# Expert numbers unpacked by division in PE's straight code, and adapter loads put first in the last stage

**Profile.** How to read it: one execution, slowest core, us unless ns; L and a number is a source line. 1 busy time by engine, 2 the same in 40 slices (tenths; PEclk the granted TensorE clock), 3 DMA queues, 4 the chain that set the end, 5 groups by cost and what they waited for, 6 DMA issues and landing times.

```text
span 1747.2 us, 32849 instructions
## 1 busy us (share of the span) xinstructions
PE 1679.0 (96%) x11482; PEld 1425.9 (82%) x11483; DVE 806.1 (46%) x1449; ACT 665.8 (38%) x1212; POOL 365.7 (21%) x267
## 2 busy tenths in 40 slices
PE   6998989898999999999999999999999999999999
PEld 5876767677888888887888888788889999898988
DVE  5675665754333333333677777611112332333332
ACT  5675666654333333333555554512122211111110
POOL 0111101012121232123334334321212221111110
PEclk9999999999999999999999999999999999999999
DMA  8674655642232323234443443243436544323231
GB/s 303 242 284 176 209 194 193 234 169 92 96 116 99 107 99 119 97 108 118 138 131 108 126 150 110 99 167 123 166 127 146 133 104 111 106 94 111 88 119 53
DMA packets 154150, 243.04 MB, mean 139 GB/s; under 512 B 84060, under 2 KB 100444, under 8 KB 153572
## 3 DMA queue, kind: packets, MB, share of 16 engines
q1 hardware_dynamic: 144868, 233.75, 41.1%
q10 hardware_dynamic: 9216, 8.39, 1.4%
HBM read 178.90 MB, written 63.20 MB: 139 GB/s over the span
## 4 chain that ended last, share of the span: by engine, by line
PE 85%; DVE 4%; issue 4%; DMA 3%; ACT 3%; SPq 1%; ACTq 0%; DVEq 0%
PE acc L777 51%; PE acc L652 12%; PE wps L777 6%; DVE wc L1133 2%; PE xps L887 2%; PE xps L762 2%; DMA la_raw<-in_L_cond_lora_A_w 2%; PE xps L870 2%; PE xps L751 2%; PE xps L709 2%; PE wps L684 2%; PE xps L627 1%; DVE c_sum L1161 1%; DMA wc_raw<-in_L_cond_weight 1%; SPq L462 1%
## 5 line engine op out<-in xcount | busy, mean ns | idle before, releaser
L777 PE MATMUL acc<-w_hi,act_hi 128*128 128x512 f32 (+1 forms) x1280 | 498.8, 390 | 2.6 <-DVE w_lo L1176 1.8
L777 PE MATMUL acc<-w_lo,act_hi 128*128 128x512 f32 (+1 forms) x1280 | 488.3, 382 | 0.0
L777 PE MATMUL acc<-w_hi,act_lo 128*128 128x512 f32 (+1 forms) x1280 | 488.3, 381 | 0.0
L1394 POOL TENSOR_TENSOR act_lo<-act_raw,act_hi 128x1024 fp32r<-128x1024 f32 x92 | 232.0, 2522 | 798.2 <-ACT act_hi L986 798.2
L777 PEld LDWEIGHTS acc<-w_hi,act_hi 128*128 128x128 f32 x1280 | 240.8, 188 | 50.1 <-issue 3.2
L652 PE MATMUL acc<-wc,x_st 128*128 x1024 | 259.6, 407 | 21.6 <-DVE c_sum L1161 9.5
L777 PEld LDWEIGHTS acc<-w_hi,act_lo 128*128 128x128 f32 x1280 | 240.5, 188 | 45.9
L777 PEld LDWEIGHTS acc<-w_lo,act_hi 128*128 128x128 f32 x1280 | 241.1, 188 | 42.2
L652 PEld LDWEIGHTS acc<-wc,x_st 128*128 128x128 f32 x1024 | 193.1, 193 | 74.0 <-issue 35.0
L1227 DVE TENSOR_SCALAR nat<-acc 128x512 f32<-128x512 f32 x64 | 44.3, 692 | 245.8 <-PE acc L777 245.8
L986 ACT ACTIVATE act_hi<-act_raw 128x1024 fp32r<-128x1024 f32 x92 | 98.5, 1071 | 67.7 <-PE wps L848 67.0
(11 more groups left out here) (145 smaller groups left out, 2229.6 us busy)
## 6 DMA issues: line engine op xcount, KB each, us to landing
wc_raw<-in_L_cond_weight SPq DMA_DIRECT2D x64, 512.0 KB, 6.2
x_tr<-xT_d SPq DMA_DIRECT2D x48, 512.0 KB, 3.3
act_raw<-cT_d SPq DMA_DIRECT2D x48, 512.0 KB, 4.1
gl_st<-g_d SPq DMA_DIRECT2D x64, 136.5 KB, 2.8
x_in<-in_x SPq DMA_DIRECT2D x16, 512.0 KB, 3.8
xT_d<-x_tr SPq DMA_DIRECT2D x16, 512.0 KB, 3.6
cT_d<-cT_sb ACTq DMA_DIRECT2D x64, 128.0 KB, 2.6
w_raw<-in_L_attn_w_qkv SPq DMA_DIRECT2D x16, 512.0 KB
```

Source lines behind the costliest of these rows:

```text
L777: last = nc.tensor.matmul(dst, a[:, u, k, :], w[:, k, cols], start=(k == 0 and n == 0), stop=(close and k == KC - 1 and n == 2))
L1394: nc.gpsimd.tensor_tensor(act_lo[:, u, :, :], act_raw[:, u, :, :], act_hi[:, u, :, :].bitcast(F32), ALU.subtract).then_inc(act_lo_ready[u], 1)
```

**Timings so far.**

- median of 3 runs: 1749.66 us (1747.01 to 1749.69)
- the profiled execution: 1748.95 us, span 1747.2 us
- PE busy (matmuls): 1679.0 us, 96% of the span
- DVE, ACT, POOL busy: 46%, 38%, 21%
- chain that ended last: PE 85%, DVE 4%, issue 4%, DMA 3%, ACT 3%
- mean granted clock of PE: 0.992 of full speed

**Computes.**

```python
c = einsum('bsi,boi->bso', x, cond_weight[itok_B_3_7])       # first stage
q, k, v = split(clip(c @ w_qkv.T, -8, 8), 3)
q, k = layer_norm(q), layer_norm(k)
x = x + causal_alibi_attention(q, k, v) @ w_out.T            # 32 heads of 32
y = x @ base_weight.T + base_bias                            # last stage, from here
y = y + (x @ lora_A[itok_B_6_15].T) @ lora_B[itok_B_6_15].T  # rank 16
out = x + y @ W.T + b + top1_gated_lora(y)                   # ranks 8, 16, 32, 64
```

**Change tried.** In the first stage PE's 16 tiles of each quarter are written out instead of looped over. At the start DVE packs the 32 expert numbers, eight to a 32-bit word (8 to the power 8 values); PE loads a word once for eight sequences and gets each number from it by an integer division and a remainder. In the last stage SP issues the next tile's A and rows of `g_d` ahead of the activations of the tile after it.

```diff
+        ids_pack = sb("ids_pack", [1, B // PACK], I32)          # PACK = 8
...
-            def load_lora(t, i, u):
+            def load_lora_a(t):
                 adapters = [sp.value_load(...) for s in range(2)]
                 if not (isinstance(t, int) and t == 0):
                     sp.wait_ge(la_turned, t)
                 for s, n in enumerate(adapters):
                     sp.dma_start(la_raw[s * RANK:(s + 1) * RANK, :], ...).then_inc(la_loaded[s], 16)
+
+            def load_lora_rows(t, i, u):
                 if isinstance(t, int) and t < 2:
                     sp.wait_ge(g_stored, 16 * LT)
...
             def main_last(t, i, u):
+                if not (isinstance(t, int) and t == NT - 1):
+                    load_lora_a(t + 1)
+                    load_lora_rows(t + 1, i + u, 1 - u)
                 if not (isinstance(t, int) and t >= NT - 2):
                     load_act(F, t + 2, i + 1, u)
-                if not (isinstance(t, int) and t == NT - 1):
-                    load_lora(t + 1, i + u, 1 - u)
...
             def tiles(q):
+                packed = None
                 def main(t, j, u):
+                    nonlocal packed
-                    if q == 0 and not (isinstance(t, int) and t == NT - 1):
+                    if q == 0 and t < NT - 1:
                         turn_x(t + 1, j + u, 1 - u)
                     for s in range(2):
-                        e = pe.value_load(ids_sb[0:1, bass.ds(2 * t + s, 1)], min_val=0, max_val=E - 1)
+                        if (2 * t + s) % PACK == 0:
+                            n = 2 * t // PACK
+                            packed = pe.value_load(ids_pack[0:1, n:n + 1], min_val=0, max_val=E ** PACK - 1)
+                        e = packed // E ** ((2 * t + s) % PACK) % E
...
                 if q == 0:
+                    pe.wait_ge(ids_packed, PACK)
                     turn_x(0, 0, 0)
-                over_tiles(pe, main, partial(turn_c, q))
+                for t in range(NT):
+                    main(t, t // 2, t % 2)
+                    if t:
+                        turn_c(q, t - 1, (t - 1) // 2, (t - 1) % 2)
...
+            dve.wait_ge(ids_in, 32)
+            experts = ids_sb[0:1, 0:B].rearrange("a (n k) -> a n k", k=PACK)
+            nc.vector.tensor_copy(ids_pack[:, :], experts[:, :, PACK - 1]).then_inc(ids_packed, 1)
+            for k in range(1, PACK):
+                dve.wait_ge(ids_packed, k)
+                nc.vector.scalar_tensor_tensor(ids_pack[:, :], ids_pack[:, :], float(E), experts[:, :, PACK - 1 - k], ALU.mult, ALU.add).then_inc(ids_packed, 1)
             dve.wait_ge(cols_in, 64)
```

More of the change, by code:

```diff
@@ L44, in adaln_attention_ffn @@
     OB = QO // P
+    PACK = 8
     RANK = lora_a.shape[1]
@@ L184, in adaln_attention_ffn @@
         acc3 = [acc[0], acc[1], wps[0]]
+        ids_packed = sem("ids_packed")
         ids_in, ident_ready, cols_in, cols_scaled, consts_ready = (
@@ L548, in main_combine @@
                     spread_bias()
-                    load_lora(0, 0, 0)
+                    load_lora_a(0)
+                    load_lora_rows(0, 0, 0)
             def store_lora(t):
```

**Predicted.** With PE busy for 96% of the span, only gaps on PE were taken as time to win. The sum was 1749.66 - 9 (last stage) - 2 (first stage) = 1738.7 us, range 1731 to 1750, chance 0.75 for faster.

**After the run.** New time over old: 0.9949, so faster.

The changed kernel takes 1739.78 us (median of 5, 1739.66 to 1741.32) against 1749.66 us (median of 5, 1747.01 to 1750.80): ratio 0.9949, 95% interval 0.9938 to 0.9961, so 9 to 10 us are won. 1738.7 us had been forecast. The two stages moved in opposite directions, though, and neither by what was forecast.

What follows compares the result with a forecast made beforehand.

Steps and rivals of the forecast that it cites:

- its two terms: Last stage: nearly all of PE's 9.2 us wait for A back, say 9; first stage: about 2 us of issue.
- The main cause of the gain: Last stage: A, issued before the held activation load, lands most of a tile sooner, ending PE's 14 waits at L832.
- this term: Last stage: nearly all of the 9.2 us that PE waits for A at L832 comes back, say 9 us.
- The second step: First stage, PE: straight code may return about 2 us of the 2.9 us (12 waits) on issue.
- ACT's and DVE's order stays: First stage: PE's 9.5 us wait for c_sum comes from ScalarE's and VectorE's order of work, which stays.
- The rival named in the prediction: PE's sequencer: unhidden division costing 0.2 us more at each of 4 x 32 sequences adds 25.6 us, 1766 us; slower: chance 0.12.
- The eight operations on DVE at the start: Kernel start: eight small VectorE operations run while the weights are still landing; no time was counted for them.

**Why the prediction was right, and where it was wrong.**

The total, forecast at 1738.7 us and measured at 1739.8, was right, but its closeness is luck: neither of its two terms was, and their errors of 3 and about 7 us partly cancel.

The main cause of the gain was named rightly. SP's queue issues in order; the next adapter's A stood behind an activation load that is held until `lora_u` has run, and PE waited for A in each tile of the last stage. With the order of loads changed alone the kernel took 1736.6 us against 1749.0, 12.4 us less; with only A put ahead 1737.1 against 1753.0; with only the rows put ahead and A left behind 1762.7 against 1753.0. The wait, 9.2 us before, is gone from the trace.

The size of this term was forecast as 9 us, from the 9.2 us of recorded waits, and measured as 12.4. The step that failed is taking the recorded wait for the whole price. A tile of the last stage fell from 17.22 to 16.37 us, by 0.85 us, while the wait was 9.2 / 14 = 0.66 us on average. The rest is in the product behind the wait: in the chain it took 0.40 us after the gap and takes 0.17 now that PE arrives without one. 14 times 0.23 us, with the 9.2, makes 12.4 us.

The second step, that straight code returns about 2 us of issue in the first stage, was wrong in sign: with the first stage's change alone the kernel took 1754.1 us against 1749.0, ratio 1.0033 (1.0020 to 1.0046). The 2 us of issue did vanish from PE's gaps (2.9 us before, 0.9 after, without three gaps that wait for the weights), and nothing was won by it: the wait for c_sum, the sum by which DVE frees PE's accumulator, grew from 9.5 to 19.6 us. A pair of tiles there is set by a round of PE, ACT and DVE: PE's result, ACT's copies, c_sum on DVE, and PE's answer to c_sum. The prediction said that ACT's and DVE's order stays, and still counted PE's issue gap as time to win; that gap lies in the other tile of the pair, where the round has slack. What PE does add to the round is its answer, and the change made it longer: from 0.13 us to 0.31 to 0.34, because the division is computed in the address operation behind the wait and three waits are joined ahead of that operation. In the chain of the last quarter a pair grew from 8.96 to 9.14 us. With the division done ahead of the wait, and the waits so apart, the answer was 0.13 us, the pair 8.98 and the kernel 1736.3 us, as fast as with the order of loads alone; with only the division moved the answer was 0.24 us, the pair 9.04 and the kernel 1736.7.

The longer pairs are not the whole of the 5.1 us. From its fifth tile to its last each of the three later quarters took 49.4 to 49.5 us with the first stage's change, 48.7 to 49.1 in four profiles with PE's loop: about 1.8 us in all, an estimate. Another 1 to 1.5 us is a later start, below. The rest is within what one profile differs from the next by.

The rival named in the prediction, division that PE can't hide, was a part of the real effect, but at 0.1 us once in a pair of tiles, not 0.2 us in each of 128 sequences; elsewhere it hides behind queued matmuls. The joined waits add another 0.1 us. With a value load for each sequence in straight code a pair took 9.15 us (9.13 with the division, as medians) and the kernel 1741.3 us, so the division is not dearer than what it replaced: in straight code, either lands on the round.

That the round and not PE alone set the stage was shown from the other side: with ACT's loop written out and its store issued after x_st's copy, on top of the division ahead of the wait, a pair fell to 7.99 us and the kernel to 1719.3 us, ratio 0.9816. With PE's old loop and value loads kept and ACT changed in the same way a pair took 8.37 us and the kernel 1721.8, ratio 0.9833, so most of it comes from ACT's code.

The eight operations on DVE at the start were forecast to be hidden. In the profile after they ran from 2.8 to 4.2 us, and PE's first matmul, at 8.6 us, waited for weights to land. Still, the first expert matmul started at 39.2 to 41.2 us in the eight profiles with PE's code written out, at 37.9 to 39.2 in the five with its loop. In each of the eight PE waits 0.9 to 1.6 us for one more landing of weights between 30 and 33 us, in the five 0.2 us at most. The profiles after and before:

```profile
30.43 1.09 PE L635 MATMUL xps<-ident,wc_raw 128*128 128x128 f32 x8 [1.59 <-DMA wc_raw<-in_L_cond_weight]
```

```profile
30.50 1.09 PE L627 MATMUL xps<-ident,wc_raw 128*128 128x128 f32 x8 [0.18 <-DMA wc_raw<-in_L_cond_weight]
```

Why those weights land later stays open: all eight also have the packing, so packing and written-out code were not tried apart.

**What to carry to other kernels.**

Before counting an engine's gaps as time to win, follow the round that sets the period: a faster link that is not on it wins nothing, and an operation placed behind the wait on it costs in every turn (here 0.18 us a pair). In straight code, look at what lies between the last semaphore and the first useful instruction: compute addresses ahead of the wait, and give the wait that comes last an operation of its own. In an in-order queue, put the transfer that is released earliest and needed soonest ahead of one that is held.

**What was not expected of the hardware.**

- With three waits joined ahead of it a PE operation started 0.146 us after the releasing instruction's end; with the last wait alone, 0.039 us after it.
- A division, remainder and address took 0.10 to 0.16 us in one operation of PE's sequencer, an address alone 0.046 us; a value load took 0.30 us, and the operations with it 0.17 us.
- With 1.2 us of waiting in a tile of 18 us (17.3 us in 14 waits, with the rows put ahead of the activations and A left behind) the granted clock of the last stage, a mean between 1.2 and 2.4 GHz, fell to 0.93 in some stretches, and 24 matmuls took 5.72 us in place of 4.18; in the kernel before, with 9.2 us in 14 waits, its mean was 1.00.
